# Local attention layers of a decoder: rotation products from PSUM, a norm product moved to GpSimd, scores on diagonal quadrants

### Which function is being tuned?

```python
def l2norm(t):
    return t / jnp.clip(jnp.linalg.norm(t, axis=-1, keepdims=True), 1e-12)

def _layer(x, wqkv, qs, ksc, wo, lg, lb, w1, b1, w2, b2):
    h = shift_token(x)
    q, k, v = jnp.split(h @ wqkv, 3, axis=-1)
    q, k, v = (to_heads(q), to_heads(k), to_heads(v))
    q = l2norm(q) * qs
    k = l2norm(k) * ksc
    # q * cos * scale + rotate_half(q) * sin * scale, k likewise over scale
    q, k = rotary_xpos(q, k)
    # softmax of 8 * q k^T under a causal mask, times v
    o = local_attention(q, k, v)
    x = x + o @ wo
    # shift_token, layer norm
    h = norm(shift_token(x)) * lg + lb
    a, g = jnp.split(h @ w1 + b1, 2, axis=-1)
    h = a * jax.nn.gelu(g, approximate=False)
    return x + h @ w2 + b2
```

### Which lines change?

ScalarE still squares q and k, but no longer copies them to RAW. VectorE takes both rotation products straight from the PSUM bank; the first goes to RAW, the second to `pairs`, which is now double by tile. GpSimd adds the two into RAW as before. The product of q with its inverse norms moves from VectorE to GpSimd; that of k was there already. The transposed q is copied in one instruction of 128 partitions instead of two of 64, with no zeros beside it. The scores of a head pair become two products of 64x64 weights on the diagonal quadrants in place of one of 128x128. The causal minimum and the maximum over a row stay on VectorE under a new name (`mx` for `min`). PSUM banks, ranks and assumed durations are new for all steps, and with them the queues of all four engines. The diff, cut (the new LOCAL_RANK, renamed semaphores and the other rows are left out):

```diff
-LOCAL_BANK = {"q": (1,), "k": (4,), "tq": (2,), "tk": (3,), "sc": (5,), "v": (6,), "tp": (3,), "va": (2, 5), "out":
-              (6,), "st": (4,), "hn": (6,), "ug": (7,), "ua": (0,), "dn": (0,), "ag": (0,), "x": (0,), "fy": (1,),
-              "fx": (1,)}
...
+LOCAL_BANK = {"q": (6,), "k": (1,), "tq": (5,), "tk": (4,), "sc": (3,), "v": (3,), "tp": (7,), "va": (0, 2), "out":
+              (0,), "st": (4,), "hn": (6,), "ug": (7,), "ua": (1,), "dn": (0,), "ag": (3,), "x": (6,), "fy": (1,),
+              "fx": (4,)}
...
 LOCAL_ROWS = [
-    ("pe.q", 0.95, ["x"], "act.q"), ("act.q", 1.0, ["pe.q"]), ("pe.k", 0.95, ["x"], "act.k"), ("act.k", 1.0, ["pe.k"]),
+    ("pe.q", 0.9, ["x"], "dve.mq"), ("act.q", 0.6, ["pe.q"]), ("pe.k", 0.9, ["x"], "dve.mk"), ("act.k", 0.6, ["pe.k"]),
     ("dve.r0", 0.65, ["act.q"]), ("dve.r1", 0.9, ["act.k", "dve.r0"]), ("act.rn", 0.5, ["dve.r1"]),
-    ("dve.mq", 1.3, ["act.q"]), ("pool.aq", 1.05, ["dve.mq"]), ("dve.mk", 1.3, ["act.k"]), ("pool.ak", 1.05, ["dve.mk"]),
-    ("dve.zq", 0.75, ["pool.aq", "act.rn"]), ("pool.zk", 1.05, ["pool.ak", "act.rn"]),
-    ("pe.tq", 0.5, ["dve.zq"], "act.tq"), ("act.tq", 1.17, ["pe.tq"]),
-    ("pe.tk", 0.5, ["pool.zk"], "act.tk"), ("act.tk", 0.5, ["pe.tk"]),
-    ("pe.sc", 0.9, ["act.tq", "act.tk"], "dve.min"), ("dve.min", 1.42, ["pe.sc"]), ("pool.ce", 1.05, ["dve.min"]),
-    ("act.ex", 0.55, ["pool.ce"]), ("dve.sum", 0.9, ["act.ex"]), ("pool.pn", 1.2, ["dve.sum"]),
-    ("pe.v", 0.95, ["act.ex"], "act.v"), ("act.v", 0.5, ["pe.v"]), ("pe.tp", 0.5, ["pool.pn"], "act.tp"),
-    ("act.tp", 0.5, ["pe.tp"]), ("pe.va", 0.65, ["act.tp", "act.v"], "act.ot"), ("act.ot", 0.6, ["pe.va"]),
+    ("dve.mq", 1.4, ["act.q"]), ("pool.aq", 1.05, ["dve.mq"]), ("dve.mk", 1.4, ["act.k"]), ("pool.ak", 1.05, ["dve.mk"]),
+    ("pool.zq", 1.05, ["pool.aq", "act.rn"]), ("pool.zk", 1.05, ["pool.ak", "act.rn"]),
+    ("pe.tq", 0.5, ["pool.zq"], "act.tq"), ("act.tq", 0.6, ["pe.tq"]),
+    ("pe.tk", 0.5, ["pool.zk"], "act.tk"), ("act.tk", 0.6, ["pe.tk"]),
+    ("pe.sc", 0.95, ["act.tq", "act.tk"], "dve.mx"), ("dve.mx", 1.45, ["pe.sc"]), ("pool.ce", 1.05, ["dve.mx"]),
...
-LOCAL_RINGS = {"act.q": (("dve.r0", 1), ("pe.tq", 3)), "act.k": (("dve.r1", 1), ("pe.tk", 3)), "dve.mq": (("pool.aq", 1),),
-               "dve.mk": (("pool.ak", 1),), "pe.tq": (("pe.sc", 2),), "pe.tk": (("pe.sc", 2),), "pe.sc": (("act.ex", 2),),
...
+LOCAL_RINGS = {"act.q": (("dve.r0", 1),), "act.k": (("dve.r1", 1),), "dve.mq": (("pool.aq", 2), ("pe.tq", 3)),
+               "dve.mk": (("pool.ak", 2), ("pe.tk", 3)), "pe.tq": (("pe.sc", 2),), "pe.tk": (("pe.sc", 2),), "dve.mx": (("act.ex", 2),),
...
-        M1, M2 = pairs[:, 0:2, :], pairs[:, 2:4, :]
         SQ2 = [pr[:, i, 4:8, :, :].rearrange("p h b k -> p (h b k)") for i in range(2)]
         RAW = big[:, ewidth:ewidth + RAWS * 1024].rearrange("p (t i n) -> p t i n", t=RAWS, i=2)
         KT = [pT[:, 1, 0:4, :], pT[:, 1, 4:8, :]]
-        QMs = [QM, ON[:, :, :, :].rearrange("p t b n -> p (t b n)").rearrange("p (j b c q) -> p j b c q", j=4, b=2, c=2)]
+        QT = [QM[:, 2 * i:2 * i + 2, :, :, :].rearrange("p a b c q -> p (a b c q)").rearrange("p (j n) -> p j n", j=4) for i in range(2)]
         oT0 = pT[:, 0, :, :].rearrange("p (j r) n -> p j (r n)", j=2).rearrange(
             "p j (r b q) -> p j r b q", r=4, b=2)
         VS = G
...
                         i = 0 if step == "q" else 1
                         pe.wait_ge(f0_in if l == 0 else f1_in, 16)
                         pe.wait_ge(ht_ready, n + 1)
-                        mm(fill(b_[0], (q_raw, k_raw)[i])[:, :], h, early_w(f"f{l}.wqkv", 512 * i, 512 * i + 512),
+                        mm(fill(b_[0], (q_product, k_product)[i])[:, :], h, early_w(f"f{l}.wqkv", 512 * i, 512 * i + 512),
                            start=True, stop=True).then_inc((fq_full, fk_full)[i], 1)
                     if step == "v":
                         mm(fill(b_[0], v2_ready)[:, :], h, early_w(f"f{l}.wqkv", 1024, 1536),
...
                         ps = fill(b_[0], f_capped)
                         for p in range(4):
                             for b in range(2):
-                                last = mm(ps[:, p * P + b * S:p * P + (b + 1) * S],
-                                          QMs[t % 2][:, p, b, :, :].rearrange("p c q -> p (c q)"),
-                                          KT[t % 2][:, p, b * S:(b + 1) * S], start=True, stop=True)
+                                for c in range(2):
+                                    r, m = slice(c * S, (c + 1) * S), slice(b * S, (b + 1) * S)
+                                    last = mm(ps[r, p * P + b * S:p * P + (b + 1) * S], QT[t % 2][r, p, m], KT[t % 2][r, p, m],
+                                              start=True, stop=True)
                         last.then_inc(f_scored, 1)
                     if step == "tp":
                         pe.wait_ge(pn_ready, n + 1)
...
                         if n >= 1:
                             act.wait_ge(q_summed, n)
                         act.activation(SQ2[0], bank[LOCAL_BANK["q"][0]][:, :], ACT.Square).then_inc(q_squared, 1)
-                        if n >= RAWS:
-                            act.wait_ge(tq_full, n - RAWS + 1)
-                        act.copy(RAW[:, n % RAWS, 0, :], bank[LOCAL_BANK["q"][0]][:, :]).then_inc(q_raw, 1)
                     if step == "k":
                         act.wait_ge(fk_full, n + 1)
                         if n >= 1:
                             act.wait_ge(ss_ready, n)
                         act.activation(SQ2[1], bank[LOCAL_BANK["k"][0]][:, :], ACT.Square).then_inc(k_squared, 1)
-                        if n >= RAWS:
-                            act.wait_ge(tk_full, n - RAWS + 1)
-                        act.copy(RAW[:, n % RAWS, 1, :], bank[LOCAL_BANK["k"][0]][:, :]).then_inc(k_raw, 1)
                     if step == "rn":
                         act.wait_ge(ss_ready, n + 1)
                         inverse_roots(rn[:, t, :], ss[:, t, :]).then_inc(rn_ready, 1)
...
                         if n >= 2:
                             act.wait_ge(f_scored, n - 1)
                         act.wait_ge(tq_full, n + 1)
-                        for c in range(2):
-                            r = slice(c * S, (c + 1) * S)
-                            last = act.copy(QMs[t % 2][r, :, :, c, :].rearrange("p a b q -> p (a b) q"),
-                                            bank[LOCAL_BANK["tq"][0]][r, :].rearrange("p (a q) -> p a q", q=S))
-                        last.then_inc(qm_ready, 1)
+                        act.copy(QT[t % 2], bank[LOCAL_BANK["tq"][0]][:, :].rearrange("p (a n) -> p a n", a=4)).then_inc(qm_ready, 1)
                     if step == "tk":
                         if n >= 2:
                             act.wait_ge(f_scored, n - 1)
...
             def first_ffn():
                 def products(l, t, n, i):
 
-                    z = RAW[:, n % RAWS, i, :]
-                    tt(M1[:, i, :].rearrange("p (h d) -> p h d", d=S), z.rearrange("p (h d) -> p h d", d=S),
+                    z = bank[LOCAL_BANK["qk"[i]][0]][:, :]
+                    tt(RAW[:, n % RAWS, i, :].rearrange("p (h d) -> p h d", d=S), z.rearrange("p (h d) -> p h d", d=S),
                        bc(rot[:, l, 2 * i, :], [P, 8, S], 1), ALU.mult)
                     swapped = bass.AP(tensor=z.tensor, offset=z.offset + 32, ap=[z.ap[0], [S, 8], [-32, 2], [1, 32]])
                     table = rot[:, l, 2 * i + 1, :].rearrange("p (c d) -> p c d", c=2)
-                    return tt(M2[:, i, :].rearrange("p (h c d) -> p h c d", h=8, c=2), swapped, bc(table, [P, 8, 2, 32], 1),
-                              ALU.mult)
+                    return tt(pairs[:, 2 * (n % 2) + i, :].rearrange("p (h c d) -> p h c d", h=8, c=2), swapped,
+                              bc(table, [P, 8, 2, 32], 1), ALU.mult)
 
                 rstd_before = due.now(rstd_ready)
                 due(rstd_ready, 3 * MT)
...
                         dve.wait_ge(q_summed, n + 1)
                         ts(ss[:, t, :], ss[:, t, :], 1e-24, None, ALU.max).then_inc(ss_ready, 1)
                     if step == "mq":
-                        dve.wait_ge(q_raw, n + 1)
-                        if n >= 1:
-                            dve.wait_ge(q_rotated, n)
+                        dve.wait_ge(q_squared, n + 1)
+                        if n >= 2:
+                            dve.wait_ge(q_rotated, n - 1)
+                        if n >= RAWS:
+                            dve.wait_ge(tq_full, n - RAWS + 1)
                         products(l, t, n, 0).then_inc(q_product, 1)
                     if step == "mk":
-                        dve.wait_ge(k_raw, n + 1)
-                        if n >= 1:
-                            dve.wait_ge(k_rotated, n)
+                        dve.wait_ge(k_squared, n + 1)
+                        if n >= 2:
+                            dve.wait_ge(k_rotated, n - 1)
+                        if n >= RAWS:
```

(50 more changed lines are left out.)

### Where does the old version spend its time?

How to read it: one execution, slowest core, us unless ns; L and a number is a source line. 1 busy time by engine, 2 the same in 40 slices (tenths; PEclk the granted TensorE clock), 3 DMA queues, 4 the chain that set the end, 5 groups by cost and what they waited for, 6 DMA issues and landing times.

```text
span 819.0 us, 21672 instructions
## 1 busy us (share of the span) xinstructions
PE 678.8 (83%) x8144; PEld 523.5 (64%) x8144; DVE 587.6 (72%) x1594; ACT 462.2 (56%) x1136; POOL 440.3 (54%) x591
## 2 busy tenths in 40 slices
PE   5887968899988997999986799885978988955990
PEld 2576735777867785777743677645955666644990
DVE  4876969899888855788748987752557878862554
ACT  2235647487887662776722775443826756731671
POOL 3268726676655732254415877424666657553450
PEclk8667988799999998899995999867989989965995
DMA  8069000000000000000007700004124563004112
GB/s 340 11 222 136 2 1 2 1 1 2 2 1 2 1 2 1 2 3 3 4 1 87 224 3 2 3 13 98 46 59 155 182 184 103 3 30 98 58 38 84
DMA packets 49317, 45.21 MB, mean 55 GB/s; under 512 B 12896, under 2 KB 39648, under 8 KB 48704
## 3 DMA queue, kind: packets, MB, share of 16 engines
q1 hardware_dynamic: 46976, 39.23, 17.8%
q0 software_dynamic: 2240, 4.60, 1.6%
HBM read 30.94 MB, written 12.88 MB: 54 GB/s over the span
## 4 chain that ended last, share of the span: by engine, by line
PE 52%; DVE 18%; issue 10%; POOL 8%; ACT 5%; DMA 4%; SPq 1%; DVEq 0%; ACTq 0%; POOLq 0%
PE bank L889 6%; PE bank L868 6%; PE bank L877 5%; PE bank L904 3%; PE bank L1152 3%; PE bank L1078 3%; PE bank L1159 2%; PE bank L986 2%; DVE pairs L1721 2%; DVE pairs L1717 2%; POOL slots_x L2078 2%; PE bank L963 2%; DMA rel_scratch<-G 1%; PE bank L795 1%; PE bank L1012 1%
## 5 line engine op out<-in xcount | busy, mean ns | idle before, releaser
L2063 POOL TENSOR_TENSOR sm<-sm,mx 128x512 f32<-128x512 f32 x80 | 84.0, 1053 | 44.2 <-DVE mx L1638 43.7
L1251 ACT COPY pT<-bank 128x512 f32<-128x512 f32 x112 | 65.5, 585 | 46.3 <-PE bank L877 45.5
L1246 ACT ACTIVATE pr<-sm 128x512 f32<-128x512 f32 x112 | 70.2, 634 | 20.2 <-POOL sm L2063 19.6
L877 PE MATMUL bank<-W,pr 128*128 128x128 f32 x448 | 73.9, 290 | 8.3 <-ACT pT L1251 6.6
L2030 POOL TENSOR_SCALAR veps<-mv 128x1 f32<-128x1 f32 x104 | 25.3, 243 | 97.2 <-DVE mv L1573 97.1
L868 PE MATMUL bank<-pairs,Q 64*128 64x256 f32 x448 | 68.6, 427 | 2.2 <-DVE sm L1635 0.8
L2058 POOL TENSOR_TENSOR pairs<-KS,quad 128x512 f32<-128x512 f32 x48 | 50.5, 1054 | 35.5 <-ACT KS L1228 35.5
L2031 POOL TENSOR_TENSOR rstd<-veps,W 128x1 f32<-128x1 f32 x104 | 60.7, 584 | 8.7
L877 PEld LDWEIGHTS bank<-W,pr 128*128 128x128 f32 x448 | 52.0, 146 | 20.6 <-issue 10.8
L889 PEld LDWEIGHTS bank<-VX,pT 64*64 64x64 f32 x3072 | 52.1, 140 | 13.0 <-issue 6.8
L889 PE MATMUL bank<-VX,pT 64*64 64x9 f32 (+1 forms) x3072 | 56.5, 204 | 3.6 <-ACT pT L1251 1.6
(11 more groups left out here) (403 smaller groups left out, 1901.6 us busy)
## 6 DMA issues: line engine op xcount, KB each, us to landing
big<-gup SPq DMA_DIRECT2D x4, 1024.0 KB, 10.0
rel_scratch<-G SPq DMA_DIRECT2D x16, 256.0 KB, 2.7
W<-small SPq DMA_DIRECT2D x1, 3206.5 KB, 12.2
big<-early SPq DMA_DIRECT2D x2, 1557.0 KB, 8.4
slots_x<-zero SPq DMA_DIRECT2D x2, 1472.0 KB, 26.3
big<-down SPq DMA_DIRECT2D x8, 256.0 KB, 8.8
QM<-rel_scratch SPq DMA_DIRECT2D x16, 128.0 KB, 2.7
PM<-rel_scratch SPq DMA_DIRECT2D x16, 128.0 KB, 2.8
```

Of the source, the lines that this page charges most:

```text
L877: last = pe.transpose(tile(ps, p), pr[:, u % 2, 4 * h + p, :, :].rearrange("p b k -> p (b k)"), ident)
L1246: act.activation(pr[:, u % 2, 4 * h:4 * h + 4, :, :].rearrange("p g b k -> p b g k"), sm[:, 2 * (u % 2) + h, :].rearrange("p (b g k) -> p ...
L1251: act.copy(pT[:, u % 2, 4 * h:4 * h + 4, :], bank[BK[f"tu{h}"]][:, :].rearrange("p (h n) -> p h n", h=4)).then_inc(pt_ready, 1)
L2063: tt(v, v, bc(mx[:, slot, :], [P, 8, S], 2), ALU.subtract).then_inc(pcentered, 1)
```

### What were the times without the change?

| what | before |
|---|---|
| time, median of 3 runs | 818.88 us |
| the three runs | 819.7, 818.88, 815.96 us |
| the profiled execution: its span (no separate time is on record for it) | 819.0 us |
| TensorE (PE) busy | 678.8 us, 83% |
| VectorE (DVE) busy | 587.6 us, 72% |
| ScalarE (ACT) busy | 462.2 us, 56% |
| GpSimd (POOL) busy | 440.3 us, 54% |
| mean granted TensorE clock | 0.875 |
| first and last start of L963, the projections of q and k | 112.5 and 271.1 us |
| first and last start of L1028, the products with w1 | 163.4 and 315.0 us |

### What happened to the run time?

The kernel now needs 2.7% less time.

The kernel after takes 799.45 us (median of 4 runs, 796.24 to 800.08), beside 819.29 us for the kernel before: ratio 0.9725, with a 95% interval of 0.9687 to 0.9764. That is 22.5 us less by the ratio (19.8 by the medians), where 13 were forecast; 799.45 lies inside the range. The profiled execution took 800.08 us, with a span of 797.8.

A forecast was written before the change was run, and what follows sets the result against it. The prediction saw no single limiting engine in the local layers, with TensorE setting the pace after the change. From 818.9 us it took 8 for the scores and 5 for TensorE's waits, giving 806 us, range 790 to 823.

The forecast's parts named there:

- No engine stands alone as the limit: Local layers, 112 to 315 us: a relieved engine hands the limit on; only cuts to TensorE and VectorE together shorten it.
- Rotation products from PSUM: VectorE in the local layers: 64 products at 680 ns instead of 812 and 1048 save 16 us of its time.
- The scores save at most 16 us, more likely 8: TensorE's scores in the local layers: two diagonal quadrants cost between 0.75 and 1.73 us a tile, saving 8 us.
- TensorE waits some 5 us less for VectorE: Local layers: with a fifth of VectorE's load gone, TensorE's waits for it shrink by some 5 us.
- GpSimd rises to about 140 us and ScalarE falls to about 115: Busy times in the local layers: GpSimd from 121.14 to about 140 us, ScalarE from 142.85 to about 115.
- The rival: Local layers: held q and k banks and GpSimd's fifth large product cost TensorE 0.5 us a tile, 827 us; slower: 0.18.

### Why the direction was right and the size too small

The main cause: the shorter scores on TensorE and the rotation products that VectorE reads from PSUM. Each carries some 17 us of the new kernel's 799.45: with the scores of 128x128 weights put back it took 816.65 us, with q and k copied to SBUF and the products read from there 816.08 us. The new order of the queues is no gain by itself. These are the six kernels (the local stage runs from the first projection of q or k to the last product with w1, in one trace of each):

| queues and banks | weights of the scores | rotation products read | time, us | ratio to before | local stage, us |
|---|---|---|---|---|---|
| old | 128x128 | SBUF | 819.29 | 1 | 202.6 |
| old | 64x64 | SBUF | 814.21 | 0.9933 | 194.2 |
| new | 128x128 | SBUF | 829.99 | 1.0136 | 202.6 |
| new | 128x128 | PSUM | 816.65 | 0.9935 | 193.3 |
| new | 64x64 | SBUF | 816.08 | 0.9948 | 191.8 |
| new | 64x64 | PSUM | 799.45 | 0.9725 | 178.1 |

A ratio is against the kernel before as it ran beside that kernel (819.29 to 819.95 us). The last three rows also have the norm product of q on GpSimd and the transposed q in one copy; the second has only the copy, the first and the third have neither. In the new order the products from PSUM take off 16.5 us by the ratios while the scores are still long, and the short scores 15.4 while the products still read SBUF; all of it takes off 33.7. So each cut is worth much there without the other. Whether they add up exactly cannot be told: the two smaller moves are counted in both, and the third row's interval is 7 us to either side. About 11 us of the 33.7 only make up for what the third row lies above the first, which leaves the 22.5. The full change in the old order was not run, so what the order does for the shorter steps stays open.

- *No engine stands alone as the limit, and only what comes off TensorE and VectorE together shortens the stage.* Half right. In the old chain of waits VectorE had 18% and TensorE 52%; with the shorter scores alone in the old kernel VectorE's share rose to 21%, and of some 13 us off TensorE 5.5 showed. But "only together" does not hold in the new order: VectorE's relief shortened the local stage from 202.6 to 193.3 us with the old scores, and the short scores shortened it to 191.8 with the products out of SBUF. With both it took 178.1 us.
- *Rotation products from PSUM take about 680 ns instead of 812 and 1048, which saves 16 us of VectorE.* Right: 686 and 678 ns, 43.6 us instead of 59.5. Put back alone, with ScalarE's copies, they cost 17 us; with the same copies made but unread the kernel took 803.05 us, so 11 to 13 of the 17 belong to the products' reading from SBUF. The prediction's sum had nothing for this but the 5 us of waits below, so VectorE's relief was its most undersized part.
- *The scores save at most 16 us, more likely 8.* This term was too small: TensorE's busy time in them went from 32.37 to 19.20 us, 13.2 less, and a tile's scores took 1.08 us on the chain instead of 1.73. The bound of 16 us came from a values product of 0.75 us in a stretch with a mean granted clock of 0.85; at full clock it took 0.62. The Trainium skill, "TensorEngine Tiling (Array Packing)", Theoretical Speedup, has up to twofold for a dimension of at most 64; the trace agrees, with 1.6.
- *TensorE waits some 5 us less for VectorE.* This term was too small as well: its idle time in the stage fell by 7.2 us. A further 4 us of its busy time went without the scores, while its mean granted clock in the stage rose from 0.94 to 0.97. Together with the scores that is the stage's 24.5 us; behind the stage the new kernel's trace is about 4 us longer.
- *GpSimd rises to about 140 us and ScalarE falls to about 115.* Both missed, at no price. GpSimd stayed at 121 us: the five steps that it had before got shorter (for example 1443 to 1269 ns, 1119 to 1042, 1154 to 1045), 90.5 us instead of 101.2 in all, which with some 5 us from its small norm steps paid for the 16.6 us it took over. That VectorE's products left SBUF is behind most of it: with them reading SBUF again GpSimd was busy 134.2 us in the stage, with the copies made but unread 120.9. ScalarE fell to 125 us; half of the 10 us that it missed are table loads, 14 in the stage instead of 10, at 1.28 us each.
- *The rival: banks held until VectorE has read them, and a longer GpSimd queue, make TensorE wait.* These two waits are small: q's and k's projections waited 3.9 us in all for VectorE's products (6.2 us for ScalarE's copies before), and the transposes of q 1.2 us for GpSimd. That the new order could cost 11 us with the old work was in no term of the sum.

Some of the closeness of 806 to 799.45 us is therefore luck. The sum gave the two cuts 13 us, and putting them back one at a time cost 17 each; the new order, which it put at nothing, stood 11 us on the other side.

What stays open: in the traces the local stage gains 24.5 us from both cuts in the new order, but 9.3 and 10.8 from one alone. The steady part does not show this: two tiles there took 22.1 us with neither, 21.0 with the products from PSUM alone, 20.6 with the short scores alone and 20.0 with both, no more than the sum. It arises while the first four tiles fill the pipeline. From the first tile's softmax sum to the fourth's it took, in the same order, 31.3, 29.2, 30.9 and 24.9 us, and 25.2 with the copies made but unread; in the old order it was 28.4 us, and 25.8 with the short scores. In the three longest of the new order the mean granted clock from 110 to 160 us was 0.66 to 0.71, in the two shortest 0.86 and 0.88; whether it is a cause or a result, one trace of each cannot tell. The 11 us of the new order with the old work are open too: the trace has none of them in the local stage, and 5 behind it (509.3 us instead of 503.9). The norm product's move to GpSimd was not resolved: put back alone it gave 805.94 us, with an interval that overlaps the new kernel's.

### What carries over to other kernels?

Measure a cut in the kernel that it is meant for, by taking it out again, and measure the rearrangement around it on its own. Here the shorter scores were worth 5.5 us of 819 in the old kernel and 17 in the new one. The new kernel without the short scores is only 5.3 us faster than the old one; read as the price of VectorE's relief, that would miss that the new order with the old work starts 11 us behind. Operands that VectorE can take from PSUM are best left there while GpSimd works out of SBUF, since here both engines' instructions got shorter, and the copy falls away as well. A queue order fitted to one set of step durations should be timed again whenever a step changes: with the old steps the new one was no gain, 829.99 us in all against 819.95.

### What did the runs show of the hardware?

VectorE's products out of SBUF were not slow as such; they collided. Half of them took 684 ns or less, as from PSUM, and the slowest 1760 ns (min, median and max of the second product before):

```profile
L1721 DVE TENSOR_TENSOR pairs<-big x32: 676/684/1760, 116.5 to 275.3; 128x512 f32<-128x512 f32 x32
```

The same product from PSUM:

```profile
L1715 DVE TENSOR_TENSOR pairs<-bank,big x32: 672/679/681, 114.9 to 257.0; 128x512 f32<-128x512 f32 x32
```

In the kernel before, all 19 of the 64 rotation products that took over 750 ns began while a GpSimd instruction of 128x512 was running; of the other 45, 2 did. In the kernel after, 28 of the 64 began beside one, and none took over 693 ns. The slowest is longer than the median by 1076 ns, about one GpSimd instruction (1042 to 1269 ns). The Trainium skill, "SBUF — State Buffer", Who interferes with whom, says that a VectorE instruction with two SBUF inputs contends with a GpSimd instruction that reads SBUF, and that the port pair which they share is an exclusive lock. The trace agrees on both sides: VectorE's spread vanished with one input in PSUM, and GpSimd's subtraction of the row maximum had a maximum of 1489 ns before and 1044 after.

The time of products of 64x64 weights went with how many quadrants of TensorE they used: 32 records took 1.08 us on the two diagonal quadrants (the scores) and 0.62 us on all four (the values), both with 64 columns and at full clock.
